# Orders of projection and attention, and six indirect gathers in place of 24, in a fused attention and expert layer

**Profiler page.** The page is one execution under the profiler, slowest core; times in us unless marked ns, Lnnn a source line. Parts: engine busy times, 40 slices in busy tenths (PEclk is TensorE's granted clock), DMA queues, the critical chain, the costliest instruction groups (busy, mean ns, idle before and its releaser), DMA issues.

```text
span 684.7 us, 12577 instructions; the slowest of 8 cores (665.1 to 684.7 us)
## 1 busy us (share of the span) xinstructions
PE 613.8 (90%) x4283; PEld 313.3 (46%) x4283; DVE 337.9 (49%) x774; ACT 305.3 (45%) x474; POOL 147.2 (21%) x203
## 2 busy tenths in 40 slices
PE   0699999999996996888788889999999999999995
PEld 0355555445554563445444434444444444444442
DVE  5186887788898476576665740016001600160006
ACT  0233333655556565676566365115323542253224
POOL 4000110222123222644545700004000500050000
PEclk9999999999997698999999989999999999999998
DMA  8963493332003001599576730302030304030003
GB/s 142 150 116 58 62 157 46 47 47 40 9 3 123 1 3 35 122 184 151 145 127 126 130 98 1 62 0 94 1 61 1 123 1 62 1 123 1 1 0 154
DMA packets 33293, 48.03 MB, mean 70 GB/s; under 512 B 19648, under 2 KB 19664, under 8 KB 32848
## 3 DMA queue, kind: packets, MB, share of 16 engines
q0 software_dynamic: 9136, 23.09, 21.7%
q1 hardware_dynamic: 24096, 24.15, 13.1%
HBM read 57.71 MB, written 8.39 MB: 97 GB/s over the span
## 4 chain that ended last, share of the span: by engine, by line
PE 69%; DVE 8%; ACT 8%; issue 4%; DMA 4%; DVEq 3%; SPq 2%; another core or an unknown queue 2%; ACTq 0%
PE p L674 16%; PE p L649 14%; PE p L414 13%; PE p L686 7%; PE p L378 5%; PE p L530 3%; DMA cf<-bp 3%; ACT qfT L759 3%; PE p L429 2%; PE p L512 2%; ACT att L769 2%; DVE st L1091 1%; SPq L327 1%; PE p L482 1%
## 5 line engine op out<-in xcount | busy, mean ns | idle before, releaser
L1189 DVE SCALAR_TENSOR_TENSOR xr<-p,feat 128x1024 f32<-128x1024 f32 x8 | 9.8, 1225 | 212.3 <-PE p L686 212.3
L649 PE MATMUL p<-x1T,wproj 128*128 128x512 bf16 x512 | 111.8, 379 | 0.8 <-ACT wo_h L856 0.8
L674 PE MATMUL p<-wo_h,pre 128*128 128x512 bf16 x512 | 111.2, 379 | 0.0
L414 PE MATMUL p<-wproj 128*128 128x512 bf16 x480 | 108.5, 379 | 0.0
L649 PEld LDWEIGHTS p<-x1T,wproj 128*128 128x128 bf16 x512 | 49.8, 98 | 62.0 <-issue 2.5
L674 PEld LDWEIGHTS p<-wo_h,pre 128*128 128x128 bf16 x512 | 50.1, 98 | 60.4
L414 PEld LDWEIGHTS p<-wproj 128*128 128x128 bf16 x480 | 47.0, 98 | 53.7
L707 ACT CAST vx<-p 128x512 bf16<-128x512 f32 x64 | 37.4, 589 | 68.1 <-PE p L414 65.8
L246 POOL TENSOR_SCALAR_AFFINE_SELECT att<-att 128x512 bf16<-128x512 bf16 x64 | 43.2, 695 | 92.9 <-ACT att L769 92.6
L856 ACT ACTIVATE wo_h<-p,cf 128x512 bf16<-128x512 f32 x64 | 42.5, 687 | 43.5 <-PE p L649 43.5
L865 ACT ACTIVATE xn<-p,cf 128x512 bf16<-128x512 f32 x32 | 22.0, 687 | 88.5 <-PE p L674 88.5
(11 more groups left out here) (187 smaller groups left out, 800.5 us busy)
## 6 DMA issues: line engine op xcount, KB each, us to landing
xr<-xres SPq DMA_DIRECT2D x16, 512.0 KB
out<-qfT SPq DMA_DIRECT2D x15, 512.0 KB, 2.7
wproj<-xo POOLq DMA_DIRECT2D x16, 256.0 KB, 6.4
wproj<-xw POOLq DMA_DIRECT2D x16, 256.0 KB, 3.8
wproj<-wv POOLq DMA_DIRECT2D x4, 512.0 KB, 17.6
wo_h<-wo POOLq DMA_DIRECT2D x1, 2048.0 KB, 19.4
xn<-wo POOLq DMA_DIRECT2D x2, 1024.0 KB, 13.6
pre<-wk SPq DMA_DIRECT2D x4, 256.0 KB, 4.9
```

The costliest lines, as they stand in the source:

```text
L414: ins = eng.matmul(vb[n % 3], x[:, 128 * k:128 * (k + 1)], wv3[:, k, 512 * w:512 * (w + 1)], start=(k == 0), stop=(k == 7))
L649: ins = eng.matmul(g, W1E[:, 2048 * k + 128 * ft:2048 * k + 128 * (ft + 1)], x1t3[:, k, :], start=(k == 0), stop=(k == 7))
L674: ins = eng.matmul(g, W2E[:, 1024 * f + 128 * dt:1024 * f + 128 * (dt + 1)], HSB[:, 512 * f:512 * (f + 1)], start=(f == 0), stop=(f == 15))
```

**Starting point.**

- median of 3 runs: 687.82 us (685.6 to 696.73)
- profiled execution: time: 686.37 us
- profiled execution: span of the slowest core (core 3): 684.7 us
- spans of the 8 cores: 665.1 to 684.7 us
- TensorE matmul busy: 613.8 us (90%)
- VectorE busy: 337.9 us (49%)
- ScalarE busy: 305.3 us (45%)
- GpSimd busy: 147.2 us (21%)
- software DMA queue: 23.09 MB, 9136 packets

**Computes.**

```python
def step(state, xs):                       # chunked linear attention, no softmax
    att = jnp.where(mask, einsum('bhik,bhjk->bhij', qb, kb), 0.0)
    o = einsum('bhij,bhjv->bhiv', att, vb) + einsum('bhik,bhkv->bhiv', qb, state)
    return state + einsum('bhck,bhcv->bhkv', kb, vb), o
# q, k: per head layernorm over 16, times gamma plus beta, then all 16x16 products / 4
# o / (sum of att + 1e-10), then @ Wo.T
x = layernorm(x + attention(x))            # x: 4 x 4096 x 1024, 16 heads
last = x[:, -1, :]                         # the router reads the last token of a sequence
sel = argmax(softmax(gelu(last @ Wp1 + bp1) @ Wp2 + bp2))   # one of 8 experts per sequence
h = gelu(x @ W1[sel] + b1[sel])            # 1024 -> 2048
out = (h @ W2[sel] + b2[sel]) @ Wo2 + bo
x = layernorm(x + 0.3 * out)
```

**Patch.** Five things are edited together. (1) Projection: TensorE does q and k one chunk ahead of v, ScalarE does the square of the next chunk ahead of the eviction of v, and `state` follows by one chunk, not two. (2) Attention: `kq(i + 2)` stands between the two halves of `output`, the router's even steps stand ahead of `wo(i - 1, 0)`, `wo(i - 1, 1)` stands last; on ScalarE `norm1` and `std1` stand last. (3) The gathers of W1 are 2, of rows of 32 KB, not 8 of 8 KB; those of W2 are 4, of rows of 16 KB, not 16 of 4 KB. (4) Seven small loads of constants are one. (5) GpSimd's `xb` begins when all 16 chunks of x1 are there, and goes in fours.

```diff
@@ TensorE, projection
 begin()
+qk(2)
+state(0)
 for ci in range(2, 2 * NO):
-    project(ci)
+    if ci != LAST and ci + 1 < 2 * NO:
+        qk(ci + 1)
     ...
-    state(ci - 2)
+    v_proj(ci)
+    if ci == LAST:
+        qk(ci + 1)
+    if ci < 2 * NO - 1:
+        state(ci - 1)
@@ TensorE, attention
     output(i, 0)
+    if 0 < i < NO - 2:
+        kq(i + 2)
     output(i, 1)
     if i == 0:
         kq(1)
-    elif i + 2 < NO:
-        kq(i + 2)
     if i + 1 < NO:
         scores(i + 1, 0)
         scores(i + 1, 1)
+    if i in (1, 2, 3):
+        router(2 * i)
     if i > 0:
         wo(i - 1, 0)
     oT(i)
     if i + 1 < NO:
         qfT(i + 1, 0)
         scores(i + 1, 2)
         scores(i + 1, 3)
-    if i in (1, 2, 3):
-        router(2 * i)
-    if i > 0:
-        wo(i - 1, 1)
-    else:
+    if i == 0:
         router_out(0)
         router_out(1)
     if i + 1 < NO:
         qfT(i + 1, 1)
     ...
     if i in (0, 1, 2):
         router(2 * i + 1)
+    if i > 0:
+        wo(i - 1, 1)
@@ ScalarE, projection
-for ci in range(2 * NO):
-    project(ci)                 # square(ci), the two evictions of v, root(ci)
+square(0); root(0); square(1); v_out(0); root(1); v_out(1); square(2); root(2)
+for ci in range(2, 2 * NO):
     ...
+    elif ci + 1 < 2 * NO:
+        square(ci + 1)
+    v_out(ci)
+    if ci == LAST:
+        square(ci + 1)
+    if ci + 1 < 2 * NO:
+        root(ci + 1)
+    if NO <= ci < 2 * NO - 1:
+        prefix(ci - NO)
@@ ScalarE, attention
         scores(i + 1, 1)
-    if i >= 3:
-        norm1(i - 3)
+    if i in (1, 2, 3):
+        router(2 * i)
     oT(i)
     if i + 1 < NO:
         qfT(i + 1, 0)
         scores(i + 1, 2)
         scores(i + 1, 3)
-    if i >= 2:
-        std1(i - 2)
-    if i in (1, 2, 3):
-        router(2 * i)
         qfT(i + 1, 1)
     ...
         router(2 * i + 1)
+    if i >= 3:
+        norm1(i - 3)
+    if i >= 2:
+        std1(i - 2)
@@ GpSimd
-eng.indirect_dma_start(W1E[:, 2048 * k:2048 * (k + 1)], None, d["W1"], ...)      # 8 times
+eng.indirect_dma_start(W1E[:, 8192 * k:8192 * (k + 1)], None, d["W1"], ...)      # 2 times
-eng.indirect_dma_start(W2E[:, 1024 * f:1024 * (f + 1)], None, d["W2"], ...)      # 16 times
+eng.indirect_dma_start(W2E[:, 4096 * f:4096 * (f + 1)], None, d["W2"], ...)      # 4 times
-    if 4 <= i < 8:
-        load_w1(2 * i - 8)
-        load_w1(2 * i - 7)
+    if i in (4, 6):
+        load_w1((i - 4) // 2)
+    if i in (9, 10, 11, 13):
+        load_w2((9, 10, 11, 13).index(i))
 ...
+eng.wait_ge(s["p_ps"], p_o(NO - 1, 1) + 1)
+eng.wait_ge(s["x1"], NO)
 for i in range(NO):
-    eng.wait_ge(s["x1"], i + 1)
-    if i == 2:
-        eng.wait_ge(s["p_ps"], p_o(NO - 1, 1) + 1)
-    if i >= 4:
-        eng.wait_ge(s["var2"], i - 3)
+    if i >= 4 and i % 4 == 0:
+        eng.wait_ge(s["var2"], i)
     eng.tensor_tensor(xb[i % 4], vx[i][:, 0:1024], BO, ALU.add).then_inc(s["xb"], 1)
@@ SyncE
-for off, nm, n in (...):        # seven loads of 1 to 16 columns
-    eng.dma_start(CF[:, off:off + n], ...).then_inc(s["cst"], 16)
+eng.dma_start(CF[:, C_GB:C_GB + 58], d["cst"]).then_inc(s["cst"], 16)
@@ VectorE, attention
     for half in range(2):
         divide(...)
+        if i == 2 and half == 0:
+            router(3)
     ...
-    if i == 2:
-        router(3)
+    if i in (1, 2, 3):
+        router(2 * i)
     if i >= 2:
         var1(i - 2)
-    if i in (1, 2, 3):
-        router(2 * i)
```

More of the change, by code:

```diff
@@ L29 @@
 HEAD = [POS.index(p) for p in range(H)]
-C_SC, C_ME, C_MO, C_M, C_OMM, C_EPS, C_EPS4 = 0, 1, 2, 3, 4, 5, 6
-C_M8, C_GB, C_XL, C_WP2, C_BP1, C_BP2, C_B1, C_B2 = 8, 268, 300, 308, 316, 317, 325, 341
-C_E8, C_ONE, C_N = 349, 357, 485
+C_SC, C_ME, C_MO, C_OMM, C_EPS, C_EPS4 = 0, 1, 2, 4, 5, 6
+C_M8, C_GB, C_XL, C_WP2, C_BP1, C_BP2, C_M, C_B1, C_B2 = 8, 268, 300, 308, 316, 317, 325, 326, 342
+C_E8, C_ONE, C_N = 350, 358, 486
 T_ORDER = [("kq", 0), ("qfT", 0), ("qfT", 1), ("rt", 0)]
@@ L40 @@
     T_ORDER += [("kq", _i + 2)] if _i + 2 < NO else []
+    T_ORDER += [("rt", 2 * _i)] if _i <= 3 else []
     T_ORDER += [("oT", _i)]
[L42 to L45, removed]
+    T_ORDER += [("qfT", 2 * _i + 2), ("qfT", 2 * _i + 3)] if _i + 1 < NO else []
+    T_ORDER += [("rt", 2 * _i + 1)] if _i <= 2 else []
 T_AT = {u: n for n, u in enumerate(T_ORDER)}
@@ L82 @@
         "sfree qf8 eo eoz xlb t_ps t s_ps s p_ps p qf mask var1 std1 rstd1 x1 wp rt1 rt2 rt3 rt4 rt5 idx bias "
-        "w2 g_ps g bo xb var2 std2 rstd2 y st0 st1 m0 wk0 wk1 wk2 wk3 wq0 wq1 wq2 wq3 wv0 wv1 wv2 wv3 "
+        "w2 g_ps g bo xb var2 std2 rstd2 y st0 st1 m0 wk0 wk1 wq0 wq1 wq2 wq3 wv0 wv1 wv2 wv3 "
         "x0 x1b x2 x3 x4 x5 xr0 xr1 xr2 w1 xt ph yh").split()
@@ L90, in build_nc @@
     for name, shape in [
[L91 to L95, removed]
+        ("xo", [NO, 128, 1024]), ("xw", [NO, 128, 1024]), ("xres", [T // 2, D]), ("cst", [128, 58]),
+        ("wq", [128, 2048]), ("wk", [128, 2048]), ("wv", [128, 8192]), ("wo", [128, 8192]),
+        ("wp1", [128, 1024]),
+        ("W1", [E * 256, 4 * F]), ("W2", [E * 512, 4 * D]), ("b1", [E * 128, 16]), ("b2", [E * 128, 8]),
         ("wo2", [128, 8192]), ("bo", [1, D]),
@@ L199, in _ @@
             eng.iota(io[:, 0:16], pattern=[[-32, 4], [-8, 4]], base=0, channel_multiplier=1)
-            eng.iota(io[:, 16:24], pattern=[[1, 8]], base=0, channel_multiplier=8)
-            eng.iota(io[:, 24:40], pattern=[[1, 16]], base=0, channel_multiplier=16)
+            eng.iota(io[:, 16:18], pattern=[[1, 2]], base=0, channel_multiplier=2)
+            eng.iota(io[:, 24:28], pattern=[[1, 4]], base=0, channel_multiplier=4)
             eng.iota(io[:, 40:48], pattern=[[1, 8]], base=8, channel_multiplier=0).then_inc(s["iota"], 1)
@@ L249, in load_w1 @@
             def load_w1(k):
-                eng.indirect_dma_start(W1E[:, 2048 * k:2048 * (k + 1)], None, d["W1"],
+                eng.indirect_dma_start(W1E[:, 8192 * k:8192 * (k + 1)], None, d["W1"],
                                        bass.IndirectOffsetOnAxis(ap=idx[:, k:k + 1], axis=0)).then_inc(s["w1"], 16)
             def load_w2(f):
-                eng.wait_ge(s["p_ps"], p_o((2048 * (f + 1) - 1) // 2600, 1) + 1)
-                eng.indirect_dma_start(W2E[:, 1024 * f:1024 * (f + 1)], None, d["W2"],
+                eng.wait_ge(s["p_ps"], p_o((4096 * (f + 1) - 1) // 1300, 1) + 1)
+                eng.indirect_dma_start(W2E[:, 4096 * f:4096 * (f + 1)], None, d["W2"],
                                        bass.IndirectOffsetOnAxis(ap=idx[:, 8 + f:9 + f], axis=0)).then_inc(s["w2"], 16)
@@ L280, in _ @@
                                            bass.IndirectOffsetOnAxis(ap=idx[:, 24:25], axis=0)).then_inc(s["bias"], 16)
-                if 4 <= i < 8:
-                    load_w1(2 * i - 8)
-                    load_w1(2 * i - 7)
[L284 to L289, removed]
+                if i in (4, 6):
+                    load_w1((i - 4) // 2)
+                if i in (9, 10, 11, 13):
+                    load_w2((9, 10, 11, 13).index(i))
                 if i == 14:
-                    for f in range(14, 16):
-                        load_w2(f)
                     eng.wait_ge(s["t_ps"], T_AT["kq", 10] + 1)
@@ L309, in _ @@
         def _(eng):
[L310 to L316, removed]
+            for j in range(2):
+                eng.dma_start(wstage[0][:, 1024 * j:1024 * (j + 1)],
+                              d["wk"][:, 1024 * j:1024 * (j + 1)]).then_inc(s["wk%d" % j], 16)
+            eng.dma_start(CF[:, C_GB:C_GB + 58], d["cst"]).then_inc(s["cst"], 16)
             eng.wait_ge(s["v_ps"], 2)
@@ L373, in qk @@
                 n = q_n(ci)
+                eng.wait_ge(xsem[ci % NX], 16 * (ci // NX + 1))
+                if ci == NO:
+                    eng.wait_ge(s["wqc"], 4)
                 if n >= 2:
@@ L402, in begin, with v_proj @@
                 ins.then_inc(s["v_ps"], 1)
-            def project(ci):
+            def v_proj(ci):
                 x = xt[ci % NX]
[L406 to L409, removed]
                 for w in range(2):
@@ L654, in _ @@
             eng.wait_ge(s["s"], 4 * NO)
-            eng.wait_ge(s["w1"], 8 * 16)
+            eng.wait_ge(s["w1"], 2 * 16)
             eng.wait_ge(s["xt"], 64)
@@ L667, in _ @@
                 if sc == 0:
-                    eng.wait_ge(s["w2"], 16 * 16)
+                    eng.wait_ge(s["w2"], 4 * 16)
                 for dt in range(8):
@@ L693, in _, with square @@
         def _(eng):
-            def project(ci):
+            def square(ci):
                 c0 = 256 if ci < NO else 0
@@ L700, in project, with root, v_out @@
                 eng.activation(sqb[:, c0:512], qkb[n % 2][:, c0:512], AF.Square).then_inc(s["sq"], 1)
+            def root(ci):
+                c0 = 256 if ci < NO else 0
+                eng.wait_ge(s["var"], q_n(ci) + 1)
+                eng.activation(tmp[:, c0 // 16:32], st[:, 32 + c0 // 16:64], AF.Sqrt, bias=CF[:, C_EPS:C_EPS + 1],
```

(54 more changed lines are left out.)

**Effect.** The edit cost 0.88% of the run time.

The changed kernel takes 691.4 us, the median of 5 runs (690.5 to 696.0), against 685.6 us before (5 runs). The ratio is 1.0088, with a 95% interval of 1.0054 to 1.0123: slower by just under 1%, clear of the measurement's uncertainty.

What follows compares the result with a forecast made beforehand. TensorE was taken as the limit almost everywhere, so only its idle time before the expert starts at about 402 us could shrink. The terms were summed to 17 to 24 us, likeliest 21, giving 667 us, between 653 and 681.

Steps and rivals of the forecast that it cites:

- the price of the later norm1: Attention, ScalarE: norm1 moves in front of the next chunk's copy, so TensorE's gain was counted at 6 to 9 us.
- The way to the other side: Attention: long rows delay residual loads, late norm1 frees buffers later; 1.5 us more wait per chunk, about 690 us; no own chance.
- End of attention, 7 us: End of attention: xb after all of x1 and norm1 after oT give back about 7 us of TensorE's lost time.
- The wait for the copy of qfT, 6 to 9 us: Attention: kq between the halves of output gives TensorE work during ScalarE's qfT copy; 6 to 9 of 11.1 us saved.
- Start and transition, 3 to 4 us: Start: one constant load saves 1 to 2 us; last chunk's q and k one chunk earlier save about 2 us.
- Gathers, 0 to 2 us: Weight gathers: six carry the same bytes, with GpSimd issuing less; 0 to 2 us saved.

**Why the prediction was wrong.**

667 us was forecast, between 653 and 681, and 691.4 us measured; faster was forecast, and the kernel became 0.9% slower.

**The step that failed is the price of the later norm1.** The sum took 6 to 9 us out of TensorE's waits in attention; it noted that `norm1` moves in front of the next chunk's copy, and kept that term a little lower for it. For what waits for `norm1` it put nothing; that stood in the rival alone. One thing does wait: there are three buffers for the residual rows, SyncE loads the next chunk's rows into the one that `norm1` has read, and VectorE's residual sum needs them one to two chunks later. Before, the sum already waited 1.0 to 6.7 us a core for these loads, so some of them came late and had no slack to give. With `norm1` at the end of ScalarE's list each load went out later, and the waits became 17.5 to 30.4 us. With `norm1` and its square root put back, and everything else of the change kept, the kernel took 674.1 us, 1.7% faster than before (0.9832, interval 0.9779 to 0.9885), with waits of 6.2 to 10.8 us. That is the main cause of the measured time: about 17 us, 1.0088 against 0.9832 of the time before.

**The way to the other side was named, and given little.** The prediction described, as its strongest rival, long rows that hold up the residual loads and a late `norm1` that frees their buffers late, with about 690 us. That is the mechanism that the runs show. The rival had no chance of its own: 690 us is within 2% of the time before, which had 0.23 in all, against 0.72 for faster. The rows chosen for the sum were all waits that the change would take away; none showed the slack of the loads. That the rival's time is so close is in part luck: it has 1.5 us in each chunk, and the trace has six waits of up to 8.3 us on the slowest core, beside a gain of 7.5 us at the end of attention.

**Two slips in the sum.** The terms as they stand, 1 to 2, about 2, 6 to 9, about 7 and 0 to 2 us, add up to 16 to 22 us and not to 17 to 24. And the 11.1 us of waits for the copy of qfT are 18 waits of 0.6 us in the mean and 1.0 at most, in both halves of `output`, not 1 us in each second half. Neither decides the outcome.

**Two halves are needed, and neither costs much alone.** The six long gathers alone, on the kernel before, made it 0.4% faster (0.9957, interval 0.9925 to 0.9989), though on one die the residual waits rose from 5.2 to 6.7 us to 9.1 to 17.7 and the die ended 2.5 us later. The late `norm1` with the old 24 gathers took 685.9 us, no different from before. Together they took 691.4. On the die without "remote" waits, that is, without stalls of ScalarE beside the gathers' issue that the profile can't assign, the four corners read: early `norm1` with short rows 669.8 us, early with long rows 667.9, late with short rows 671.4 or 673.5 (issued in fours, or as before), late with long rows 684.8. These runs come from more than one chip; on two of them that die took 670.8 and 671.1 us with the kernel before. On the die with such stalls the corners read otherwise (687.6, 669.8, 687.2 or 679.8, and 681.2), and there the two causes are not parted. The reason is in the timeline: a residual load issued 0.6 us behind a gather of 4 MB with 32 KB rows was followed by the sum that needed it 21 us later, about the 20.2 us that such a gather takes; where a load is issued early enough, that is hidden. From its issue to a sum that does not wait, a load has 10.7 us before (core 7, 287.60 to 298.34), 7.7 us in the change and 13.3 us with `norm1` back. The Trainium skill (DMA: Bandwidth & Descriptors, Issuing engines are not separate DMA queues) says that transfers started by different engines run on the same 16 DMA engines and interleave. The trace agrees: SyncE's load landed some 21 us after its issue, with GpSimd's gather, where such loads take 5.6 us in the median. The same page (SWDGE vs HWDGE vs iDMA) says that a DMA engine changes between its queues only at packet boundaries; the packets of the gathers' queue fell from 9136 to 6544 for the same bytes. The difference, 2592, is 144 for each of the 18 gathers saved, and each has 128 rows, so by our estimate a row counts as one packet in the profile, of 32 KB now for W1; the page prefers packets of at most 4096 bytes. That fits, though no run here shows the order in which one engine takes them, nor that the profile's packets are the page's.

**A late load costs more than its wait.** After TensorE had stood 6.52 us, its next eight matmuls of `wo` took 3.04 us and not 1.89. Over attention from 290 to 400 us the mean granted clock was 0.85 to 0.91 in the change, on four cores, against 0.94 to 0.98 before and 0.98 to 1.00 with `norm1` back: beside the longer waits TensorE spent more of the time at the lower of its two levels, 1.2 GHz.

**Late issue alone explains part.** With ScalarE in the good order and only SyncE held back until the last copy of the chunk, the kernel took 680.9 us: 6.9 of the 17.3 us. There the load still goes out earlier than in the change, 9.4 us ahead of its sum, where the change has 7.7 and the good order 13.3; so most of the delay is back, and under half of the time. What makes up the rest stays open. ScalarE's order as such argues the other way: a chunk that waits for no load is 0.7 us shorter with `norm1` last (9.0 against 9.7 us).

Point by point, the other terms:

- *End of attention, 7 us.* Right. From the first matmuls of the expert to the resumption behind the last `wo`, core 3 took 14.4 us before (387.84 to 402.23) and 6.9 us after (404.86 to 411.76), 7.5 us less; the last sixteen matmuls of `wo` take 3.62 us and not 6.14. The Trainium skill (SBUF — State Buffer, Terms) says that VectorE and GpSimd share one pair of ports, held for a whole instruction, and that the loser blocks fully. The trace before agrees: the 128x1 instruction of VectorE took 7.95 us beside GpSimd's additions, and 0.16 us in most other chunks; that it stood through nearly four additions in a row (385.92 to 393.87 us, the additions from 385.35 to 393.85) is more than the page tells. It is the later `xb` that gives the gain: with `norm1` put back in front of that copy of `oT`, the same stretch still takes 6.9 us (core 3, 382.88 to 389.79).
- *The wait for the copy of qfT, 6 to 9 us.* Wrong: the wait went, and others took its place. Before, the second half of `wo` stood between the two groups of qfT transposes, and TensorE had 1.9 us of work while ScalarE copied `oT` and the first group. Now the groups follow each other, and the second waits for the copy of `oT`: up to 0.64 us in a chunk of the change, 1.38 us with `norm1` back in front of that copy; `output` waits another 0.2 to 0.3 us for the residual sum, because `wo` now ends just ahead of it. A chunk that waits for no load takes 8.6 us before (core 7, residual sums at 289.75, 298.34 and 306.92 us), 9.0 us in the change (core 1, 351.34 to 360.34) and 9.7 us with `norm1` back (core 3, 298.31, 308.05 and 317.79). On core 3, from which the prediction read its waits, a chunk took 10.4 us before; it was one of the cores with "remote" stalls, seven of them of 3.5 us.
- *Start and transition, 3 to 4 us.* Wrong, about zero. The single load of constants lands in 8.0 us and not in up to 21.8 (the first key weights, too, now come in two loads and not four), and the wait for key features fell from 2.7 to 0.9 us, but SyncE's load that waits for the last product of v went out 2.2 us later in the median of the eight cores (from 2.3 us earlier to 4.8 us later), and the first residual sum came at 236.7 to 240.3 us against 236.0 to 240.5.
- *Gathers, 0 to 2 us.* About 3 us, 0.4%, alone: not through bytes or GpSimd's time, but because one die lost some 7.5 us (681.0 to 673.5 us), with most of its "remote" stalls, while the other became 2.5 us longer.

With `norm1` in its old place the rest of the change is worth 12.5 us (686.6 to 674.1). The end of attention (7.5 us) and the gathers (3.3 us, 686.6 to 683.3) would cover nearly all of that, though the two were not run together without the rest. The reordering of the chunks, one of the two largest terms of the forecast of 21 us, shows no gain: on a core without "remote" stalls a chunk that waits for no load went from 8.6 to 9.7 us in that kernel. The late `norm1` took these 12.5 us and about 5 more.

**What to carry to other kernels.**

When a call is moved in an engine's list, follow what it frees as well as what it feeds: the last reader of a rotating buffer sets when the next load may go, and a load that today arrives with a wait of 1 us has no slack to give. Before transfers are merged into long rows, look at which small loads share their time, since such a load may land only with the big one; issued early enough, it hid that here, and the merge cost nothing (667.9 against 669.8 us on the die without stalls). Undo the parts of a compound change one at a time, also together: here neither half of the cause showed alone in the time of the slowest core.

**What the runs showed of the hardware.**

Every kernel with 24 gathers had one die on which ScalarE, and after the change VectorE too, waited for a cause that the profile calls "remote" while GpSimd issued gathers one behind the other: 24.4 us of ScalarE in 7 waits on core 3 before, up to 9.6 us in one wait where four were issued in a row, and none on the cores of the other die. With six gathers one such wait of ScalarE, of 2.9 to 5.6 us, is left on some cores. Which die it was differed between the two chips used: the first of the two on one, the second on the other. What the engines wait for there was not tried.
